# The odd experts' sums closed at expert 42 and loaded into freed weight buffers

### What does this kernel compute?

```python
def reference(x, ...):                       # x: 2 x 2048 x 256, float32
    x = layernorm(x + attention(x))          # 16 heads, relative bias, causal
    xf = x.reshape(4096, 256)
    vals, idx = top_k((xf @ Wr.T).T, 128)    # 48 experts, each takes its 128 best tokens
    w = softmax(vals, axis=-1)
    xg = xf[idx]
    h = gelu(einsum('ecd,esdm->ecsm', xg, W1) + b1)       # S = 4, M = 256
    y = einsum('ecsm,esmk->ecsk', h, W2) + b2
    y = y.reshape(48, 128, 256) * w[..., None]
    out = zeros_like(xf).at[idx.reshape(-1)].add(y.reshape(-1, 256))
    return layernorm(x + out)
```

### What was edited?

The scatters of experts 42 to 47 all go to the even array, the odd ones among them too. The odd array is complete after expert 41, and its eight chunks are loaded as soon as that scatter has landed, behind a wait for the expert whose weights lay there. For that, the tile of the odd sums changes places with that of the even sums, so that it lies in the weight buffers that come free first. The even array is loaded after the last scatter, as before. Each scatter still waits for the scatter before it on its array.

```diff
--- before.py
+++ after.py
@@ -59,6 +59,7 @@
 PAIRS = T // PAIR
 FT = 4
 CHUNKS = TILES // FT
+ODD_END = 42
 LEAD_TILE = 3
 LEAD_PER_TILE = 16
 SCORE_STEPS = [0, 4, 12, 24]
@@ -83,6 +84,13 @@
     eng.wait_ge(sem, count)
     if not isinstance(count, int):
         eng.sem_inc(passed, 1)
+
+
+def array_of(e):
+
+    if e < ODD_END:
+        return e % 2, e // 2
+    return 0, ODD_END // 2 + e - ODD_END
 
 
 def max_chunk(qb, kt):
@@ -229,6 +237,7 @@
         scattered = [s["scattered0"], s["scattered1"]]
         gathered = [s[f"gathered{n}"] for n in range(NBUF)]
         acc_loaded = [sem(f"acc_loaded{c}") for c in range(CHUNKS)]
+        odd_loaded = [sem(f"odd_loaded{c}") for c in range(CHUNKS)]
 
 
         with ExitStack() as st:
@@ -326,8 +335,8 @@
             sh = sb_in(hs)
             w1_of += [sh(f"w1_{w}", [P, S, DT, M], F32) for w in range(LOW, WBUF)]
             w2_of += [sh(f"w2_{w}", [P, S, 2 * KO], F32) for w in range(LOW, WBUF)]
+        fin_odd = sc("fin_odd", [P, CHUNKS, FT, D], F32)
         fin = sc("fin", [P, CHUNKS, FT, D], F32)
-        fin_odd = sc("fin_odd", [P, CHUNKS, FT, D], F32)
         fstats = sc("fstats", [P, CHUNKS, FT, 6], F32)
         fmv = sc("fmv", [P, CHUNKS, FT, 2], F32)
         fvar = sc("fvar", [P, CHUNKS, FT], F32)
@@ -581,11 +590,13 @@
 
             out_flat = out.rearrange("b t d -> (b t) d")
 
-            for side in range(2):
-                sp.wait_ge(scattered[side], 16 * (E // 2))
+            sp.wait_ge(scattered[1], 16 * (ODD_END // 2))
             for c in range(CHUNKS):
-                for side, dst in enumerate((fin, fin_odd)):
-                    sp.dma_start(dst[:, c], sum_rows(acc_of[side], c)).then_inc(acc_loaded[c], 16)
+                sp.wait_ge(s["h_ready"], 2 * (E - WBUF + LOW + c // 2) + 2)
+                sp.dma_start(fin_odd[:, c], sum_rows(acc_of[1], c)).then_inc(odd_loaded[c], 16)
+            sp.wait_ge(scattered[0], 16 * (E - ODD_END // 2))
+            for c in range(CHUNKS):
+                sp.dma_start(fin[:, c], sum_rows(acc_of[0], c)).then_inc(acc_loaded[c], 16)
             for c in range(CHUNKS):
                 sp.wait_ge(s["fin_done"], c + 1)
                 if c == CHUNKS - 1:
@@ -681,8 +692,8 @@
                     hold(pool, s["xg_turned"], e + GAHEAD - NBUF + 1, s["pool_passed"])
                     gather(e + GAHEAD, w + GAHEAD)
                 hold(pool, s["y2_scaled"], e + 1, s["pool_passed"])
-                side = w % 2
-                wait(pool, scattered[side], 16 * (e // 2))
+                side, earlier = array_of(e)
+                wait(pool, scattered[side], 16 * earlier)
                 nc.gpsimd.indirect_dma_start(
                     out=acc_of[side], out_offset=bass.IndirectOffsetOnAxis(ap=idx_s[:, w % NBUF, :], axis=0),
                     in_=y_sb[:, w % NBUF], in_offset=None, compute_op=ALU.add).then_inc(scattered[side], 16)
@@ -708,7 +719,8 @@
                 scatter(E - SB + w, w, w + GAHEAD < SB)
 
             for c in range(CHUNKS):
-                pool.wait_ge(acc_loaded[c], 32)
+                pool.wait_ge(odd_loaded[c], 16)
+                pool.wait_ge(acc_loaded[c], 16)
                 nc.gpsimd.tensor_tensor(fin[:, c], fin[:, c], fin_odd[:, c], ALU.add).then_inc(s["fin_added"], 1)
 
 
@@ -1143,8 +1155,9 @@
                 dve.wait_ge(s["y2_ready"], e + 1)
                 dve.wait_ge(s["small_copied"], e + 1)
 
-                if not (isinstance(e, int) and e < NBUF):
-                    dve.wait_ge(scattered[n % 2], 16 * (e // 2 - 1))
+                if e >= NBUF:
+                    side, earlier = array_of(e - NBUF)
+                    dve.wait_ge(scattered[side], 16 * earlier + 16)
                 V.tensor_copy(idx_s[:, n, :], idx[:, bass.ds(e, 1)])
                 V.tensor_scalar(y_sb[:, n], ps[:, 6 + n % 2, 0:D], gate_c[:, n], None, ALU.mult
                                 ).then_inc(s["y2_scaled"], 1)
```

### What does the profiler show before the change?

How to read it: one execution, slowest core, us unless ns; L and a number is a source line. 1 busy time by engine, 2 the same in 40 slices (tenths; PEclk the granted TensorE clock), 3 DMA queues, 4 the chain that set the end, 5 groups by cost and what they waited for, 6 DMA issues and landing times.

```text
span 1587.7 us, 30602 instructions
## 1 busy us (share of the span) xinstructions
PE 1360.3 (86%) x12032; PEld 658.1 (41%) x12032; DVE 1074.2 (68%) x3162; ACT 743.5 (47%) x1204; POOL 242.9 (15%) x294
## 2 busy tenths in 40 slices
PE   6999999999999999999999999997910079999990
PEld 4554333333333333333333333323800069999980
DVE  4478778778777877887877787731889923333335
ACT  2433565565555555555555555574410034444444
POOL 3323000000000000000000000001400034444435
PEclk9999999999999999999999999998955579999995
DMA  5876523023323023023122100002786039899868
GB/s 167 253 251 220 136 84 95 9 80 99 101 85 97 13 79 78 31 79 74 35 78 68 42 6 6 9 5 72 229 315 215 0 116 257 232 251 260 229 167 324
DMA packets 157167, 196.35 MB, mean 124 GB/s; under 512 B 29440, under 2 KB 117504, under 8 KB 155936
## 3 DMA queue, kind: packets, MB, share of 16 engines
q1 hardware_dynamic: 147808, 181.81, 37.2%
q0 software_dynamic: 9216, 12.59, 3.9%
HBM read 149.75 MB, written 48.75 MB: 125 GB/s over the span
## 4 chain that ended last, share of the span: by engine, by line
PE 71%; DVE 15%; ACT 6%; DMA 3%; issue 2%; SPq 2%; POOL 1%; ACTq 0%; DVEq 0%; POOLq 0%
PE banks L1336 15%; PE banks L1325 14%; PE banks L1283 13%; PE banks L1511 12%; PE banks L1297 5%; ACT probs L756 5%; DVE dump L930 4%; PE banks L1526 3%; DVE top_i L1070 2%; DVE top_v L1067 2%; PE banks L1257 2%; DVE logits L1074 2%; DVE mpart L934 2%; PE banks L1444 1%; PE banks L1348 1%
## 5 line engine op out<-in xcount | busy, mean ns | idle before, releaser
L756 ACT ACTIVATE probs<-banks 128x1024 f32<-128x1024 f32 (+3 forms) x640 | 538.3, 893 | 412.5 <-PE banks L1297 319.2
L930 DVE CUSTOM_DVE_ANT_0 dump<-banks,bq 128x512 f32<-128x512 f32 (+3 forms) x896 | 520.7, 631 | 145.3 <-PE banks L1325 143.3
L1325 PE MATMUL banks<-K,Q 96*128 96x512 bf16 (+3 forms) x1280 | 435.9, 351 | 15.9 <-DVE mpart L930 5.0
L1283 PE MATMUL banks<-Q,K 99*128 99x512 bf16 (+3 forms) x1280 | 402.4, 349 | 14.6 <-ACT probs L756 11.5
L1336 PE MATMUL banks<-probs,Vs 128*32 128x512 f32 (+3 forms) x2560 | 300.0, 541 | 0.2 <-ACT probs L756 0.2
L1325 PEld LDWEIGHTS banks<-K,Q 96*128 96x128 bf16 x1280 | 123.9, 97 | 317.7 <-DVE mpart L930 148.0
L934 DVE TENSOR_REDUCE mpart<-banks 128x1 f32<-128x512 f32 (+3 forms) x384 | 189.5, 551 | 53.6 <-PE banks L1325 53.1
L1511 PE MATMUL banks<-xgT,w 128*128 128x128 f32 x1536 | 195.3, 286 | 1.2 <-DVE xgT L1129 1.2
L1283 PEld LDWEIGHTS banks<-Q,K 99*128 99x128 bf16 x1280 | 121.3, 98 | 176.6 <-ACT probs L756 106.7
L1511 PEld LDWEIGHTS banks<-xgT,w 128*128 128x128 f32 x1536 | 186.2, 198 | 9.6 <-issue 9.6
L815 ACT ACTIVATE hid<-banks,b_c 128x128 f32<-128x128 f32 x384 | 109.8, 368 | 151.8 <-PE banks L1511 151.8
(11 more groups left out here) (138 smaller groups left out, 1075.8 us busy)
## 6 DMA issues: line engine op xcount, KB each, us to landing
w<-L_ffn_W SPq DMA_DIRECT2D x48, 1024.0 KB, 6.3
bq<-bias_wide SPq DMA_DIRECT2D x8, 2048.0 KB, 8.2
w<-L_ffn_W SPq DMA_DIRECT2D x48, 256.0 KB, 9.6
v_groups<-v_st SPq DMA_DIRECT2D x8, 1024.0 KB, 8.0
Vs<-v_groups SPq DMA_DIRECT2D x8, 1024.0 KB, 5.6
q_split<-parts SPq DMA_DIRECT2D x48, 128.0 KB
k_split<-parts SPq DMA_DIRECT2D x48, 128.0 KB
Q<-q_split SPq DMA_DIRECT2D x32, 192.0 KB, 3.0
```

The costliest lines, as they stand in the source:

```text
L756: nc.scalar.activation(probs[:, kt % 2, half, :, q0:QB], ps[:, 2 * half:2 * half + 2, q0:QB], ACT.Exp).then_inc(s["exp_done"], 1)
L930: V.tensor_tensor_reduce(out=dump[:, place, 0:width], in0=bank[:, 0:width], in1=bq_of[p][:, h, col:col + width][:, ::-1], scale=1.0, scala ...
L1283: last = mm(ps[:, h, q0:QB], lhsT=Ks[p][0:ROWS + MROWS, h, kt * P:(kt + 1) * P], rhs=Qs[p][0:ROWS + MROWS, h, qb * QB + q0:(qb + 1) * QB], ...
L1325: mm(ring_bank(g, (t, h))[:, 0:(hi - lo) * P], lhsT=Qs[p][0:ROWS, h, i * P:(i + 1) * P], rhs=Ks[p][0:ROWS, h, lo * P:hi * P], start=True, ...
```

### How fast was the old version?

| What | Value |
|---|---|
| Time, median of 3 runs | 1587.45 us (1586.42 to 1588.65) |
| Profiled execution, its time and span | 1589.7 us, 1587.7 us |
| TensorE busy, whole span | 1360.3 us (86%) |
| VectorE busy, whole span | 1074.2 us (68%) |
| GpSimd busy, whole span | 242.9 us (15%) |
| TensorE, VectorE, GpSimd busy, 1538 to 1543 us | 5.00, 1.24, 1.55 us |
| TensorE, VectorE, GpSimd busy, 1563 to 1568 us | 0.00, 4.86, 4.58 us |
| DMA, 1528 to 1533 us | share 0.64, 215 GB/s |
| DMA, 1538 to 1543 us | share 0.24, 26 GB/s |
| DMA, 1563 to 1568 us | share 1.03, 419 GB/s |
| Load of a chunk of a sum array (x16) | 512 KB, median 9.1 and 9.9 us to landing |

### What was predicted before the run?

The prediction took the kernel to be bound by waits through the last scatter, the first loads and GpSimd's sums. Chain +5.8 us less 2.7 us saved gave about +3 us: 1590.7 us, range 1587.6 to 1594.6.

### Did it help?

Slower: a run takes 1.0% more time than it did.

With the change the kernel takes 1601.99 us (median of 4 runs, 1601.21 to 1605.2), against 1586.93 us for the kernel before (4 runs, 1584.33 to 1588.65). The ratio is 1.010, with a 95% interval of 1.008 to 1.012: slower by 15 us.

A forecast was written before the change was run, and what follows sets the result against it.

The forecast's parts named there:

- The direction of the scatter chain: Scatters 42 to 47 on one array end later, costing more than the halved load saves; about +3 us in sum.
- The size of the chain: Scatters 42 to 47, each waiting for the one before: last landing near 1558, 5 to 6.5 us later, entered as +5.8.
- The quiet scatter itself: A scatter without loads beside it takes 3.73 us from issue to landing; scatters 45 to 47 follow at 3.8 us each.
- scatter 42: First scatter of the chain, issued at 1528.04 beside the weight loads: 7.5 us to landing, as before the change.
- scatter 43: Second scatter of the chain, beside the early odd loads: 6 to 7.5 us, landing at 1541.7 to 1543.1.
- GpSimd sets the pace: In the eight final sums GpSimd, not data, sets the distance, so the rest of the ten us of transfer removed is hidden.
- The first sum: Its 4.43 us wait for the second operand shrinks by 1.3 to 1.8 us with one operand to load.
- this last part: Loads and sums after the last scatter: some 2.7 us gained, from the first sum's and the seventh sum's waits for data.

### Why was the prediction wrong?

The main cause, outright: the scatters of the last six experts became one chain in which each waits for the landing of the one before, just while 4.2 MB of early loads stretched its first two (9.1 and 8.0 us from issue to landing, against 7.5 and 3.7 before). From the start of the last scaling to the first load behind the last scatter the kernel took 4.56 us before and 16.05 after, 11.5 of the 15 us that were lost. Three microseconds more were lost behind it, because the sums on GpSimd, no longer held back by their data, held up short steps of VectorE.

- **The direction of the scatter chain: right.** It was forecast that one array costs more than the halved load brings. With the single array alone, and both loads behind it, the stretch took 10.26 us, 5.7 more than before.
- **The size of the chain: too small, +5.8 forecast, +11.5 measured.** One term was left out: a scatter isn't issued at the landing it waits for but 0.73 us later (landing at 1547.74, next issue at 1548.47). Five links make 3.65 us. The quiet scatter itself was right, 3.73 to 3.8 us forecast and 3.66 to 3.83 measured. Two terms were too small: scatter 42 took 9.1 us where 7.5 was put, and scatter 43 8.0 us where 6 to 7.5 was, while the loads kept all DMA engines busy (share 1.05 at 400 GB/s from 1536 to 1541 us, where it was 0.24 or less from 1538 to 1548 before). The six landings and five links, 9.1 + 8.0 + 3.73 + 3.83 + 3.75 + 3.66 + 3.65, are the 35.7 us from the issue of scatter 42 to the landing of the last one, where some 30 were forecast (1528.04 to 1558).
- **The traffic by itself is not the cause.** With the early loads kept and the late odd experts sent to a third array (never loaded, so that their share is left out), scatters 42 to 44 took 9.3, 8.2 and 7.3 us, and the first load behind the last one came only 0.44 us late. It needs the chain to turn stretched scatters into a late end: chain alone 5.7 us, loads alone 0.4, both 11.5. The Trainium skill, page "DMA: Bandwidth & Descriptors", section "Queues, rings and completion order", says that each DMA engine takes turns between its queues by packets. The trace agrees as far as it shows it: beside full queues of loads the scatters went on, at about twice their time (8.0 us against 3.7).
- **"GpSimd sets the pace" of the sums, so that the rest of the halved load is hidden: wrong.** The distance of 2.56 us between sums was that of the data. In it one pair of chunks arrived, 1.05 MB, which is 410 GB/s, and the DMA engines stood at a share of 1.02 to 1.03 there; the profile puts the idle 0.21 us ahead of a sum down to the load. With the data there, eight sums took 18.44 us, 2.31 each, where before they took 21.35 from the first start to the last end. So there were 2.9 us to be gained from the halved load, and they were given back in a new wait.
- **The new wait.** During a sum VectorE's short step `fshift` on four elements (two inputs from SBUF, one output) isn't finished: it took 2.17 us and ended with the sum, against 0.16. The step `fvar` ahead of it was held to the end of a sum before the change too (0.84 us, until 1565.15, where a sum ended at 1565.12). But then came the gap in which GpSimd waited for data, and `fshift` started at 1565.26, just ahead of the next sum at 1565.34. Without the gap `fvar` ends with one sum and `fshift` with the next, so VectorE finished one chunk in 4.6 us, two sums. When the last sum ended ScalarE had scaled two of the eight chunks, where before it had scaled five, and it goes at 2.07 us a chunk. From the first sum to the end it was 33.24 us after, 30.22 before, and 33.24 with the early loads alone. With each sum from the fourth on made to wait for VectorE it was 30.15. The Trainium skill, page "SBUF — State Buffer", section "Who interferes with whom", has this as a lock: VectorE and GpSimd share a pair of ports, an instruction of VectorE with two inputs in SBUF needs it against one of GpSimd that reads SBUF, and the second one waits for the whole of the first. The trace agrees for `fshift`: 2.17 us under a sum and 0.16 without, while `bn_stats`, with one input, kept its 0.41 us. `fvar`, a `tensor_scalar` with one input, was held as well.
- **The first sum, forecast 1.3 to 1.8 us sooner: 0.13 sooner, though its data was 1.6 us sooner.** Before, both operands had landed 4.8 us after the first load's issue, and the sum started 0.4 us later (5.19 in all). After, the one operand still to be loaded landed in 3.2 us, as much sooner as was forecast, but the sum started 1.9 us later (5.06 in all). In the other three kernels the first sum started 4.91 to 5.13 us after the first load's issue as well, with its data there after 3.8 to 5.0. What holds it is not shown; the cause stays open.

The forecast for this last part was 2.7 us of gain, and it lost 2.9; the chain was 5.7 us longer than forecast. The two together are the 11.3 us between 1590.7 and 1601.99.

### What carries over to other kernels?

Before the work of two parallel chains is put onto one of them, work out what one link costs: issue to landing, plus the time from landing to the next issue, against the distance at which the work arrives. Here it was 4.5 us against 2.2 at the end. Before a transfer is moved forward into a quiet stretch, look for a serial chain of small transfers in that stretch, since it pays for every one that the traffic stretches. And where two engines alternate at an even distance, look whether data or an engine sets it; taking the wait for data away may close the gap in which the other engine got its steps done.

### What did the runs show of the hardware?

- A scatter that adds 128 rows of 1 KB took 3.66 to 3.91 us from issue to landing on quiet DMA engines. Of the scatters from expert 42 on, those beside loads took 7.3 to 9.3 us. From a landing to the issue of the scatter that waits for it GpSimd took 0.73 us, in all four kernels where a scatter waited so.
- VectorE's `fshift` on 4 elements per partition took 2.17 to 2.19 us under back-to-back sums of GpSimd, and each ended when a sum did. The step `fvar` (one input) was held as well, 0.58 to 0.69 us there and 0.61 to 1.60 in the kernel before, against 0.17, while the reciprocal between them took its 0.17 us. Making GpSimd wait, so that sums came every 2.83 us instead of 2.31, made the stretch 3.1 us shorter.
- GpSimd started the first sum 4.9 to 5.2 us after the first load's issue in all five kernels, between 0.1 and 1.9 us after the data had landed. Why is not shown.
